# Cross-attention over 16 tiles on one core: first scores later in the step, transpose one step later, x loaded a chunk per step

## The chip, the cores and the metric

The kernel runs on one core of a Trainium2 chip. The core has TensorE (matrix multiplication into PSUM banks), ScalarE (activations), VectorE and GpSimd (elementwise work and reductions) and SyncE, which here only issues DMAs. The engines run their instruction lists side by side and wait for each other on semaphores. The metric is the device time of one execution in microseconds.

## The reference, cut to what matters

```python
q = split_heads(hidden @ w_q); k, v = split_heads(text @ w_k), split_heads(text @ w_v)
out_text = merge(softmax(q k^T / sqrt(32)) v)                    # 120 text keys
k_ip, v_ip = split_heads(ip @ w_k_ip), split_heads(ip @ w_v_ip)  # 8 further keys
out_ip = merge(softmax(q k_ip^T / sqrt(32) + mask_ip) v_ip)      # mask from boxes
out = (out_text + out_ip) @ w_out + b_out + hidden
```

There are 4 batches of 2048 queries with 640 features and 20 heads of 32; everything is float32.

## The kernel before

**Tiling.** The queries are cut into 16 tiles (`TILES`) of 512 (`W`), four per batch. The 20 heads are cut into 5 groups (`G`) of 4 heads (`J`). The work on tile t and group g is called unit (t, g); 80 units in all. `keys_and_values` first computes the keys, values and masks of all batches and puts them in DRAM; `attention` does the rest. Products that need more precision than one pass gives are split into a high and a low part: `x_hi`, `x_lo`, `q_hi`, `q_lo`, `att_hi`, `att_lo`, so a projection of one of 5 feature chunks is three matmuls.

**What happens to a unit.** Its queries are projected (`project`, 15 matmuls). ScalarE rounds them to q_hi (`q_high`), VectorE takes the rest (`q_low`), and three DMAs put them in the rows of `stack`, where mask rows are loaded too. Then the scores are computed a first time, queries on the partitions, in four blocks of 128 queries (`lse_scores` with rt 0 to 3, 4 matmuls each), alternately into two PSUM banks (`l_bank`). VectorE takes each block's maximum and copies the scores of the 8 extra keys (`read_scores`); ScalarE computes the exponentials with their sums (`exps_and_sums`, four activations per block). The bank is free for the block after the next only then. After the last block, `ip_low`, GpSimd's `ip_shift`, ScalarE's `ip_exps`, GpSimd's `ip_sum` handle the extra keys, then `exponents` (VectorE), `logs` (ScalarE) and `shifts` (GpSimd) make each query's logarithm of the sum. `turn` transposes them on TensorE, `copy_rows` (ScalarE) copies them and a DMA adds them to `stack`. The second scores (`score`, two pairs of heads, keys on the partitions) are then already normalised in the exponent: `exps` gives probabilities, `values` multiplies them with V, `att_high` and `att_low` split the result. `output` computes one of 5 output chunks of a tile (15 matmuls), `finish` on VectorE adds bias and residual, and SyncE stores it.

**The order.** All of it is a software pipeline written out by hand. Each engine runs its own `iteration` for every tile, and in it one step for every g. Step (t, g) projects unit (t, g); `earlier(t, g, n)` is the unit n steps before. The step works on a = one unit before (first scores), b = two before (logarithms, transpose), s = four before (second scores, values), and on output chunk o of the tile before or the one before that. So the order in TensorE's step is: score pair 0 of s; projection chunks 0 to 2; score pair 1 of s; block 0 of a; chunks 3 and 4; values of s; block 1 of a; output chunks 0 to 2; block 2 of a; transpose of b; output chunks 3 and 4; block 3 of a. In the fill (tiles 0 and 1) parts are missing: second scores begin at step (0, 4), outputs at (1, 4). After the last tile TensorE runs `finish`, which completes what is left, and the other engines run one more `iteration`.

**SyncE's list.** In step (t, g): store of an output chunk; at the first tile of a batch, keys and values of the group (four DMAs); at g = 1 all five chunks of the next tile's x (`load_x`); mask rows; a residual chunk; q_hi (two DMAs) and q_lo of this unit; the transposed rows of b. It waits in this order, and a DMA behind a wait is issued after it.

**x.** `x_sb` holds one tile. In step g = 4 VectorE (`x_high`) and GpSimd (`x_low`) split the next tile's x, chunk by chunk, as the projections of group 4 free `x_hi` and `x_lo`.

## Time and profile before

| | us |
|---|---|
| median of 3 runs | 1045.81 (1040.33 to 1053.72) |
| the profiled execution | 1043.69 |
| its span, first to last instruction | 1041.9 |
| mean granted TensorE clock, share of full speed | 0.971 |
| DMA queue: bytes, share of 16 engines | 157 MB, 73.3% |

The profile shows one execution. Its page gives busy times per engine, and the trace behind it can be asked for the timeline (every instruction with start and duration), for waits (who waited for whom) and for busy times in chosen stretches. Weight loads (PEld) are shown apart from matmuls (PE) and overlap them. The ends of matmuls are modelled: start-to-start distances are firmer than durations. The span begins with about 87 us of weights, keys and values, which the change doesn't touch.

### The profile page before, as it was taken

The page shows a single profiled execution, that of the slowest core. Times are in us where ns is not written, and L with a number is a line of the kernel's source. Part 1 is how long each engine was busy: PE and PEld are TensorE (multiplying, and loading weights), DVE is VectorE, ACT ScalarE, POOL GpSimd, SP SyncE. Part 2 cuts the span into 40 slices and gives each one's busy share as a digit, 9 for nine tenths or more (in the row PEclk, how much of TensorE's full clock was granted, in tenths as well). Part 3 has the DMA queues.
Part 4 walks back from the last instruction along what each step waited for, and adds up shares of the span by engine and source line. Part 5 has one row for each costly group of instructions (what it writes and reads, how often), then busy time and mean ns, then how long its engine had stood idle before and what let it go on. Part 6 is the DMA issues. An engine that isn't in the chain of part 4 may idle for free. (4 is left out here: it accounts for less than half of the span.)

```text
span 1041.9 us, 17494 instructions
## 1 busy us (share of the span) xinstructions
PE 981.2 (94%) x4995; PEld 720.9 (69%) x4995; DVE 546.5 (52%) x1390; ACT 761.6 (73%) x3149; POOL 254.2 (24%) x641
## 2 busy tenths in 40 slices
PE   8994688999999999999999999999999999999995
PEld 3563555677777677777777777777776777777763
DVE  0411454556564465656564656565664656575521
ACT  0221687878888688888887888888887888888840
POOL 0000141414141141414141414132231424141110
PEclk9997798899999899999999999999999999999998
DMA  9845777687778787778778877868687877778623
GB/s 328 298 177 119 105 97 129 106 172 135 166 130 182 137 173 138 144 160 127 172 142 188 155 169 127 181 120 177 124 171 157 141 171 131 177 128 127 129 64 101
DMA packets 97506, 158.28 MB, mean 152 GB/s; under 512 B 11494, under 2 KB 27235, under 8 KB 97155
## 3 DMA queue, kind: packets, MB, share of 16 engines
q1 hardware_dynamic: 97411, 157.17, 73.3%
q8 instruction: 40, 0.66, 0.3%
q14 instruction: 55, 0.45, 0.2%
HBM read 66.44 MB, written 25.07 MB: 88 GB/s over the span
## 5 line engine op out<-in xcount | busy, mean ns | idle before, releaser
L716 ACT ACTIVATE l_bank<-l_bank,low 128x120 f32<-128x120 f32 x1280 | 430.6, 342 | 26.2 <-DVE ip_s L803 24.6
L799 DVE TENSOR_REDUCE low<-l_bank 128x4 f32<-128x480 f32 x320 | 209.8, 656 | 250.7 <-PE l_bank L546 250.7
L546 PEld LDWEIGHTS l_bank<-kst,stack 101*128 101x128 f32 x1280 | 186.3, 193 | 131.1 <-issue 65.4
L716 ACT ACTIVATION_READ_ACCUMULATOR l_bank<-l_bank,low 128x1 f32 x1280 | 275.7, 215 | 0.0
L546 PE MATMUL l_bank<-kst,stack 101*128 101x128 f32 x1280 | 193.7, 274 | 34.8 <-DMA stack<-q_lo 19.8
L707 ACT ACTIVATE probs<-s_bank 128x1024 f32<-128x1024 f32 x160 | 164.3, 1027 | 29.4 <-PE s_bank L558 29.3
L529 PE MATMUL q_bank<-x_lo,wq_hi 128*128 128x512 f32 x390 | 162.2, 416 | 7.4 <-DMA kst<-coef_r 7.4
L530 PE MATMUL q_bank<-x_hi,wq_lo 128*128 128x512 f32 x390 | 158.1, 405 | 0.0
L531 PE MATMUL q_bank<-x_hi,wq_hi 128*128 128x512 f32 x390 | 157.8, 405 | 0.0
L591 PE MATMUL o_bank<-att_lo,wo_hi 128*128 128x512 f32 x370 | 156.1, 422 | 1.3 <-DVE res L843 1.3
L593 PE MATMUL o_bank<-att_hi,wo_hi 128*128 128x512 f32 x370 | 145.8, 394 | 0.0
L592 PE MATMUL o_bank<-att_hi,wo_lo 128*128 128x512 f32 x370 | 145.7, 394 | 0.0
L905 POOL TENSOR_TENSOR ip_s<-ip_s,low 128x128 f32<-128x128 f32 x80 | 34.3, 429 | 404.6 <-DVE low L809 404.6
L737 ACT ACTIVATE q_hi<-q_bank 128x512 fp32r<-128x512 f32 x78 | 46.6, 597 | 88.2 <-PE q_bank L531 88.2
L558 PE MATMUL s_bank<-stack,kst 105*128 105x512 f32 x320 | 106.1, 413 | 0.0
L934 POOL TENSOR_TENSOR x_lo<-x_sb,x_hi 128x512 fp32r<-128x512 f32 x75 | 95.3, 1287 | 2.5 <-DVE x_hi L791 2.5
L529 PEld LDWEIGHTS q_bank<-x_lo,wq_hi 128*128 128x128 f32 x390 | 76.0, 195 | 22.5 <-DMA kst<-coef_r 7.9
L531 PEld LDWEIGHTS q_bank<-x_hi,wq_hi 128*128 128x128 f32 x390 | 75.8, 194 | 18.1
L570 PE MATMUL pv_bank<-probs,v_now 128*32 128x512 f32 x640 | 87.0, 616 | 0.0
L530 PEld LDWEIGHTS q_bank<-x_hi,wq_lo 128*128 128x128 f32 x390 | 75.9, 195 | 14.5
L843 DVE SCALAR_TENSOR_TENSOR res<-o_bank,bias,res 128x512 f32<-128x512 f32 x75 | 56.3, 751 | 55.0 <-PE o_bank L593 54.8
L593 PEld LDWEIGHTS o_bank<-att_hi,wo_hi 128*128 128x128 f32 x370 | 69.4, 187 | 16.6
(111 smaller groups left out, 1038.0 us busy)
## 6 DMA issues: line engine op xcount, KB each, us to landing
stack<-q_hi SPq DMA_DIRECT2D x160, 256.0 KB
x_sb<-xT SPq DMA_DIRECT2D x80, 256.0 KB, 4.6
stack<-q_lo SPq DMA_DIRECT2D x80, 256.0 KB
res<-xT SPq DMA_DIRECT2D x80, 256.0 KB, 3.3
outT<-res SPq DMA_DIRECT2D x80, 256.0 KB, 3.6
stack<-mask_d SPq DMA_DIRECT2D x80, 40.0 KB
w_a<-wk SPq DMA_DIRECT2D x8, 320.0 KB, 5.8
w_c<-wv SPq DMA_DIRECT2D x1, 2560.0 KB, 13.6
```

What stands on the lines that cost most here:

```text
L529: nc.tensor.matmul(bank[:, :], wq_hi[:, k, cols], x_lo[:, k, :], start=k == 0, stop=False)
L530: nc.tensor.matmul(bank[:, :], wq_lo[:, k, cols], x_hi[:, k, :], start=False, stop=False)
L531: last = nc.tensor.matmul(bank[:, :], wq_hi[:, k, cols], x_hi[:, k, :], start=False, stop=k == G - 1)
L546: last = nc.tensor.matmul(l_bank[rt % 2][:, j * KEYS:(j + 1) * KEYS], stack[0:SCORED, g, j, rt * P:(rt + 1) * P], kst[0:SCORED, j, g, :], ...
L558: last = nc.tensor.matmul(s_bank[:, i, :], kst[:, j, g, :], stack[:, g, j, :], start=True, stop=True)
L591: nc.tensor.matmul(bank[:, :], wo_hi[:, k, cols], att_lo[:, place, :], start=k == 0, stop=False)
L592: nc.tensor.matmul(bank[:, :], wo_lo[:, k, cols], att_hi[:, place, :], start=False, stop=False)
L593: last = nc.tensor.matmul(bank[:, :], wo_hi[:, k, cols], att_hi[:, place, :], start=False, stop=k == G - 1)
L707: nc.scalar.activation(probs[:, 2 * pair:2 * pair + 2, :], s_bank[:, :, :], ACT.Exp).then_inc(exp_done, 1)
L716: last = nc.scalar.activation(text, text, ACT.Exp, bias=low[:, q, 0, j, rt:rt + 1], accum_out=sums[:, q, 0, j, rt:rt + 1])
L799: nc.vector.tensor_reduce(low[:, q, 0, :, rt], scores[:, :, 0:TEXT], AX_X, ALU.max, negate=True).then_inc(low_done, 1)
L934: nc.gpsimd.tensor_tensor(x_lo[:, k, :], x_sb[:, k * W:(k + 1) * W], x_hi[:, k, :].bitcast(F32), ALU.subtract).then_inc(x_lo_done, 1)
```

## The change

What it does: block 0 of a unit moves behind `values` in the next step, block 1 behind the first three output chunks, block 2 to the step's end, and block 3 to the step after, between the first three projection chunks and score pair 1. The transpose moves one step later, just ahead of that last block (unit c, three before). ScalarE, VectorE and GpSimd follow with their part; in ScalarE's step the copy of rows comes ahead of the second exp, and `q_high` behind the last block's sums and `ip_exps`; in VectorE's step `q_low` comes behind the read of block 0, and `exponents` behind `att_low`. Since the extra scores of two units now live at once, `ip_s` gets two halves. SyncE loads one x chunk in each of steps g = 0 to 2 and two at g = 3, and issues the transposed rows' DMA ahead of the q DMAs. `finish` is reordered to match.

```diff
--- before.py
+++ after.py
@@ -339,7 +339,7 @@
     kst = sb("kst", [STACK, J, G, KEYS], F32R)
     v_now = sb("v_now", [KEYS, D])
 
-    ip_s = sb("ip_s", [P, J, RT, IP])
+    ip_s = sb("ip_s", [P, 2, J, RT, IP])
     ip_t = sb("ip_t", [P, J * RT, IP // 2])
     ip_e = sb("ip_e", [P, J, RT, IP])
     low = sb("low", [P, 2, 2, J, RT])
@@ -467,15 +467,16 @@
             def iteration(t, p, b, switch):
 
                 for g in range(G):
-                    now, turned_unit = (t, g), earlier(t, g, 2)
+                    now, turned_unit = (t, g), earlier(t, g, 3)
                     if runs(t - 2, 0):
                         store(t - 2, g)
                     if switch:
                         load_kst(b, t, g)
                         load_v(b, t, g)
-                    if g == 1 and runs(t, 0) and has_next(t):
-                        for k in range(G):
-                            load_x(t + 1, k)
+                    if runs(t, 0) and has_next(t) and g < G - 1:
+                        load_x(t + 1, g)
+                        if g == G - 2:
+                            load_x(t + 1, G - 1)
                     if runs(*now):
                         column = snap(sp, t * W)
                         wait(sp, score_mm, 2 * (G * (t - 1) + g + 1))
@@ -485,6 +486,11 @@
                     tr, mr = (t - 2, g + 2) if g < 3 else (t - 1, g - 3)
                     if runs(tr, mr):
                         load_res(tr, mr)
+                    if runs(*turned_unit):
+                        tb, gb = turned_unit
+                        sp.wait_ge(rows_copied, G * tb + gb + 1)
+                        sp.dma_start(stack[SCORED:STACK, gb, :, :].bitcast(F32), by_row[:, :].bitcast(F32)
+                                     ).then_inc(m_stacked[gb], 16)
                     if runs(*now):
                         half = (p + g) % 2
                         sp.wait_ge(q_hi_done, G * t + g + 1)
@@ -494,11 +500,6 @@
                         sp.wait_ge(q_lo_done, G * t + g + 1)
                         sp.dma_start(stack[DH:2 * DH, g, :, :].bitcast(F32), q_lo[:, half, :].bitcast(F32)
                                      ).then_inc(q_stacked[g], 16)
-                    if runs(*turned_unit):
-                        tb, gb = turned_unit
-                        sp.wait_ge(rows_copied, G * tb + gb + 1)
-                        sp.dma_start(stack[SCORED:STACK, gb, :, :].bitcast(F32), by_row[:, :].bitcast(F32)
-                                     ).then_inc(m_stacked[gb], 16)
 
             sp.dma_start(kst[3 * DH:STACK, :, :, :].bitcast(F32).rearrange("r j g n -> r (j g) n"),
                          coef_r[:, :].bitcast(F32).unsqueeze(1).to_broadcast([COEF, J * G, KEYS])
@@ -597,33 +598,33 @@
 
             def iteration(t, p):
                 for g in range(G):
-                    now, a, b, s = (t, g), earlier(t, g, 1), earlier(t, g, 2), earlier(t, g, 4)
-                    o = out_unit(t, g)
+                    now, a, b = (t, g), earlier(t, g, 1), earlier(t, g, 2)
+                    c, s, o = earlier(t, g, 3), earlier(t, g, 4), out_unit(t, g)
                     half = p if g < G - 1 else 1 - p
                     if runs(*s):
                         score(*s, 0)
                     for k in range(3):
                         project(*now, k)
+                    if runs(*c):
+                        turn(*c)
+                    if runs(*b):
+                        lse_scores(*b, 3)
                     if runs(*s):
                         score(*s, 1)
-                    if runs(*a):
-                        lse_scores(*a, 0)
                     for k in range(3, G):
                         project(*now, k)
                     if runs(*s):
                         values(*s)
                     if runs(*a):
-                        lse_scores(*a, 1)
+                        lse_scores(*a, 0)
                     if runs(*o):
                         output(*o, half, range(3))
                     if runs(*a):
-                        lse_scores(*a, 2)
-                    if runs(*b):
-                        turn(*b)
+                        lse_scores(*a, 1)
                     if runs(*o):
                         output(*o, half, range(3, G))
                     if runs(*a):
-                        lse_scores(*a, 3)
+                        lse_scores(*a, 2)
 
             def last_output(m, k):
 
@@ -652,35 +653,37 @@
                 t, o = TILES - 1, TILES - 2
                 score(t, 1, 0)
                 output(o, 1, 0, range(3))
-                lse_scores(t, 4, 0)
+                turn(t, 2)
+                lse_scores(t, 3, 3)
                 score(t, 1, 1)
-                lse_scores(t, 4, 1)
                 output(o, 1, 0, range(3, G))
                 values(t, 1)
+                lse_scores(t, 4, 0)
+                output(o, 2, 0, range(3))
+                lse_scores(t, 4, 1)
+                output(o, 2, 0, range(3, G))
                 lse_scores(t, 4, 2)
-                output(o, 2, 0, range(3))
+                score(t, 2, 0)
+                output(o, 3, 0, range(3), q_bank, 0)
                 turn(t, 3)
                 lse_scores(t, 4, 3)
-                output(o, 2, 0, range(3, G))
-                score(t, 2, 0)
-                output(o, 3, 0, range(G), q_bank, 0)
                 score(t, 2, 1)
-                output(o, 4, 0, range(3), o_bank, 3)
-                turn(t, 4)
-                output(o, 4, 0, range(3, G))
+                output(o, 3, 0, range(3, G), q_bank, 0)
+                output(o, 4, 0, range(G), o_bank, 3)
                 values(t, 2)
                 score(t, 3, 0)
                 for k in range(2):
                     for m in (2, 3):
                         last_output(m, k)
                 score(t, 3, 1)
+                turn(t, 4)
                 for k in range(2):
-                    for m in (4, 0):
+                    last_output(0, k)
+                values(t, 3)
+                for k in range(2):
+                    for m in (1, 4):
                         last_output(m, k)
-                values(t, 3)
                 score(t, 4, 0)
-                for k in range(2):
-                    last_output(1, k)
                 for m in range(G):
                     last_output(m, 2)
                 score(t, 4, 1)
...
@@ -750,29 +753,30 @@
 
             def iteration(t, p):
                 for g in range(G):
-                    now, a, b, s = (t, g), earlier(t, g, 1), earlier(t, g, 2), earlier(t, g, 4)
+                    now, a, b = (t, g), earlier(t, g, 1), earlier(t, g, 2)
+                    c, s = earlier(t, g, 3), earlier(t, g, 4)
                     q = (p + g) % 2
                     if runs(*s):
                         exps(*s, 0)
                     if runs(*b):
-                        exps_and_sums(*b, 3, q)
-                        ip_exps(*b)
+                        exps_and_sums(*b, 2, q)
+                    if runs(*c):
+                        copy_rows(*c)
                     if runs(*s):
                         exps(*s, 1)
+                    if runs(*b):
+                        exps_and_sums(*b, 3, q)
+                        ip_exps(*b, q)
                     if runs(*now):
                         q_high(*now, q)
+                    if runs(*s):
+                        att_high(*s, p if g == G - 1 else 1 - p)
+                    if runs(*a):
+                        exps_and_sums(*a, 0, 1 - q)
                     if runs(*b):
                         logs(*b)
                     if runs(*a):
-                        exps_and_sums(*a, 0, 1 - q)
-                    if runs(*s):
-                        att_high(*s, p if g == G - 1 else 1 - p)
-                    if runs(*a):
                         exps_and_sums(*a, 1, 1 - q)
-                    if runs(*b):
-                        copy_rows(*b)
-                    if runs(*a):
-                        exps_and_sums(*a, 2, 1 - q)
 
             nc.scalar.preload_act_table_set("natural_log_exp_and_others")
             for k in range(G):
...
@@ -851,29 +855,28 @@
                     q = (p + g) % 2
                     split = g == G - 1 and has_next(t)
                     if runs(*b):
+                        read_scores(*b, 2, q)
+                    if split:
+                        for k in range(2):
+                            x_high(t + 1, k)
+                    if runs(*b):
                         read_scores(*b, 3, q)
                         ip_low(*b, q)
                     if split:
-                        for k in range(3):
+                        for k in range(2, G):
                             x_high(t + 1, k)
                     if runs(*a):
                         read_scores(*a, 0, 1 - q)
-                    if split:
-                        x_high(t + 1, 3)
-                    if runs(*b):
-                        exponents(*b, q)
-                    if split:
-                        x_high(t + 1, 4)
                     if runs(*now):
                         q_low(*now, q)
-                    if runs(*a):
-                        read_scores(*a, 1, 1 - q)
                     if ending and g < G - 1:
                         finish(*o, q_bank if g == 2 else o_bank)
                     if runs(*s):
                         att_low(*s, p if g == G - 1 else 1 - p)
+                    if runs(*b):
+                        exponents(*b, q)
                     if runs(*a):
-                        read_scores(*a, 2, 1 - q)
+                        read_scores(*a, 1, 1 - q)
                     if not ending and runs(*o):
                         finish(*o, o_bank)
 
...
```

## Rows read from the trace of the kernel before

**Rows 1.** The page's busy time, share of the span and instructions of each engine

```profile
PE 981.2 (94%) x4995; PEld 720.9 (69%) x4995; DVE 546.5 (52%) x1390; ACT 761.6 (73%) x3149; POOL 254.2 (24%) x641
```

**Rows 2.** Stretches: length; busy PE, PEld, DVE, ACT, POOL; PEclk; DMA share; GB/s

```profile
86.69:131.14 44.45, 29.31 (x110) 22.72 (x111) 13.73 (x39) 18.16 (x94) 3.83 (x14) 0.73 0.71 118
131.14:187.27 56.13, 45.70 (x222) 31.96 (x222) 28.35 (x80) 45.35 (x199) 16.09 (x40) 0.90 0.73 112
187.27:973.49 786.22, 776.97 (x4131) 585.99 (x4132) 466.35 (x1190) 650.68 (x2732) 228.09 (x560) 0.99 0.78 151
```

**Rows 3.** Timeline of TensorE in one step: start us, us, engine, line, tiles

```profile
504.87 0.67 PE L558 MATMUL s_bank<-stack,kst 105*128 105x512 f32 x2
...
505.38 0.39 PE L529 MATMUL q_bank<-x_lo,wq_hi 128*128 128x512 f32 x1
...
507.48 0.63 PE L558 MATMUL s_bank<-stack,kst 105*128 105x512 f32 x2
...
507.95 0.56 PE L546 MATMUL l_bank<-kst,stack 101*128 101x128 f32 x4
...
508.34 0.44 PE L529 MATMUL q_bank<-x_lo,wq_hi 128*128 128x512 f32 x1
...
509.87 1.07 PE L570 MATMUL pv_bank<-probs,v_now 128*32 128x512 f32 x8
...
510.87 0.66 PE L546 MATMUL l_bank<-kst,stack 101*128 101x128 f32 x4
...
511.37 0.44 PE L591 MATMUL o_bank<-att_lo,wo_hi 128*128 128x512 f32 x1
...
513.51 0.56 PE L546 MATMUL l_bank<-kst,stack 101*128 101x128 f32 x4
...
513.96 0.48 PE L591 MATMUL o_bank<-att_lo,wo_hi 128*128 128x512 f32 x1
...
515.83 0.45 PE L558 MATMUL s_bank<-stack,kst 105*128 105x512 f32 x1
```

**Rows 4.** Waits between 205 and 960: us in total, times, longest us

```profile
PEld l_bank L546 <- DMA stack<-q_lo: 14.1, 12, 3.6
```

**Rows 5.** The same step's timeline on VectorE, ScalarE and SyncE's queue, and three page groups

```profile
508.54 0.66 DVE L799 TENSOR_REDUCE low<-l_bank 128x4 f32<-128x480 f32 x1 [2.13 <-PE l_bank L546]
...
509.12 0.18 DVE L803 TENSOR_SCALAR ip_s<-l_bank 128x32 f32<-128x32 f32 x1
...
508.15 1.03 ACT L707 ACTIVATE probs<-s_bank 128x1024 f32<-128x1024 f32 x1
...
509.98 0.60 ACT L737 ACTIVATE q_hi<-q_bank 128x512 fp32r<-128x512 f32 x1 [0.81 <-PE q_bank L531]
...
511.86 0.61 SPq L495 DMA_DIRECT2D stack<-q_lo  x1
...
L716 ACT ACTIVATE l_bank<-l_bank,low 128x120 f32<-128x120 f32 x1280 | 430.6, 342 | 26.2 <-DVE ip_s L803 24.6
...
L791 DVE TENSOR_SCALAR x_hi<-x_sb 128x512 fp32r<-128x512 f32 x75 | 59.4, 807 | 8.3 <-PE q_bank L531 8.2
...
L934 POOL TENSOR_TENSOR x_lo<-x_sb,x_hi 128x512 fp32r<-128x512 f32 x75 | 95.3, 1287 | 2.5 <-DVE x_hi L791 2.5
```

**Rows 6.** Timeline at the first change of batch: SyncE's queue, then TensorE

```profile
327.82 2.34 SPq L439 DMA_DIRECT2D x_sb<-xT  x5
...
330.96 0.58 SPq L492 DMA_DIRECT2D stack<-q_hi  x1
...
340.39 0.90 PE L546 MATMUL l_bank<-kst,stack 101*128 101x128 f32 x3 [3.17 <-DMA stack<-q_lo]
```

**Rows 7.** Timeline of TensorE: first block of all, and two waits of the ending

```profile
100.94 0.90 PE L546 MATMUL l_bank<-kst,stack 101*128 101x128 f32 x3 [6.81 <-DMA stack<-q_lo]
...
1001.85 0.50 PE L591 MATMUL o_bank<-att_lo,wo_hi 128*128 128x512 f32 x1 [1.30 <-DVE res L843]
...
1016.54 0.51 PE L643 MATMUL o_bank<-att_lo,wo_hi 128*128 128x512 f32 x1 [1.44 <-DVE res L843]
```

More of the change, by code:

```diff
@@ L718, in exps_and_sums, with ip_exps @@
                 last.then_inc(summed_exp, 1)
-            def ip_exps(t, g):
+            def ip_exps(t, g, q):
                 act.wait_ge(ip_sub_done, G * t + g + 1)
                 wait(act, ip_summed, G * t + g)
-                nc.scalar.activation(ip_e[:, :, :, :], ip_s[:, :, :, :], ACT.Exp).then_inc(ip_exp_done, 1)
+                nc.scalar.activation(ip_e[:, :, :, :], ip_s[:, q, :, :, :], ACT.Exp).then_inc(ip_exp_done, 1)
             def logs(t, g):
@@ L801, in read_scores @@
                 if rt == 0:
-                    wait(dve, ip_exp_done, u)
-                nc.vector.tensor_scalar(ip_s[:, :, rt, :], scores[:, :, TEXT:], 1.0, None, ALU.mult
+                    wait(dve, ip_exp_done, u - 1)
+                nc.vector.tensor_scalar(ip_s[:, q, :, rt, :], scores[:, :, TEXT:], 1.0, None, ALU.mult
                                         ).then_inc(lse_read, 1)
@@ L809, in ip_low @@
                 nc.vector.tensor_reduce(low[:, q, 1, :, :].rearrange("p j r -> p (j r)"),
-                                        ip_s[:, :, :, :].rearrange("p j r n -> p (j r) n"), AX_X, ALU.max, negate=True
+                                        ip_s[:, q, :, :, :].rearrange("p j r n -> p (j r) n"), AX_X, ALU.max, negate=True
                                         ).then_inc(ip_low_done, 1)
@@ L903, in ip_shift @@
                 pool.wait_ge(ip_low_done, u + 1)
-                flat = ip_s[:, :, :, :].rearrange("p j r n -> p (j r) n")
+                flat = ip_s[:, q, :, :, :].rearrange("p j r n -> p (j r) n")
                 nc.gpsimd.tensor_tensor(flat, flat, low[:, q, 1, :, :].rearrange("p j r -> p (j r)").unsqueeze(2)
```

## The prediction

> **What bounds the kernel now.** I read the page's busy times first: TensorE 94% busy, ScalarE 73%, VectorE 52% [rows 1]. A matmul's end is modelled, so a high share alone proves little; what settles it is the start-to-start timing of one step. I name a step by the unit (t, g) it projects. In the middle of the kernel one step runs from its first score pair to the next one's, 504.87 to 515.83: 10.96 us, with no wait printed on any TensorE row [rows 3]. Seventy such steps, from 187.27 to 973.49, would take 767.2; they took 786.2 [rows 2]. So 19.0 us are lost there. The waits of that stretch name a single kind: `lse_scores` waiting for the q_lo DMA, 14.1 us in 12 events on the weight loads [rows 4]; the rest is the slower clock and drain around those events.
>
> The wait is produced like this. A unit's first block of scores stands behind the first nine projections of the next step (507.95, that is 3.1 into it). Its last operand is issued at 511.86, 7.0 into the step before, and is used at 507.95 + 10.96 = 518.91: the DMA has 7.05 us [rows 3, 5]. An ordinary step fits into that. Where a new batch starts, SyncE issues key and value tiles and then all five x chunks at 327.82, so the q DMAs are issued at 330.96 only, and the block waits 3.17 us until 340.39 [rows 6]. Without the wait the block would have begun at about 337.1, its step at 334.0 and the step before at 323.0; q_hi is ready 5.7 into a step (509.98 + 0.60 less 504.87), at 328.7: 2.2 us of lateness are SyncE's list, the rest is the 1.25 MB of x in the rings.
>
> Two more stretches are looser than a step: the fill, 86.69 to 187.27, at a mean clock of 0.73 and then 0.90 [rows 2], with a wait of 6.81 us for the first q DMA; and the ending, 973.49 to 1041.9, with one-off waits of 1.30 at 1001.85 and 1.44 at 1016.54 [rows 7].
>
> **The new step, laid out with the old durations.** No engine gets or loses an instruction; only order, and one buffer, change. From [rows 3], by starts: score pair to projections 0.51; nine projections 2.10; score pair to block 0.47; block to next group 0.39 to 0.40 (0.50 right behind `values`); six projections 1.53; `values` 1.00; nine output matmuls 2.14, six with a block 1.87; the transpose 0.05 (513.51 + 0.40 to 513.96). New order, from 0: score pair; projections 0.51; transpose 2.61; last block (unit b) 2.66; score pair 3.06; projections 3.57; `values` 5.10; first block (unit a) 6.10; outputs 6.60; block 8.74; outputs 9.13; block 10.60; next score pair 11.00. The one difference is a second score pair followed by projections (0.51 for 0.47): **step 11.00 instead of 10.96, +2.8 us over 70 steps**.
>
> Does another engine fit under 11.00? A block's scores reach VectorE 0.59 after the block starts and ScalarE about 1.4 after it (508.54, 509.12 + 0.18); four exponentials with sums take about 1.34 (342 ns each, the next beginning a little before one ends), a pair of scores reaches ScalarE after 0.67 and takes 1.03, about 0.93 of it before the next can begin; q_hi is ready 1.64 after the six projections begin and occupies about 0.5 [rows 5]. ScalarE: exp of pair 0 at 0.71; sums of the third block 1.64 to 3.0; copy of rows 2.97; exp of pair 1 at 3.77, ending 4.80; sums of the last block 4.70; the small exponential 6.03; q_hi 6.34; att_hi 6.83; sums of the first block 7.62 to 9.0; logs about 9.1; sums of the second block 10.3 to 11.65. The next exp may begin at 11.71, so the ring closes with 0.06 to spare, and the exp behind it has 0.6 more. `values` needs the exp that ends at 4.80 and stands at 5.10: **0.2 to 0.3 us of margin, where before it was 0.7** (509.18 to 509.87). VectorE: third block 0.47, last 3.26, first 6.80, q_lo 7.6, att_lo 8.15, exponents 8.8 to 9.5, second block 9.5, the output 10.8. In the x step its five `x_high` pieces (0.81 us each) lie in 1.4 to 3.0 and 4.45 to 6.8, before the first block needs it. GpSimd's `x_low` pieces (1.29 each) stand behind the small shift, the small sums and the shifts of unit b; the last three run from 10.5 to 14.4, and TensorE asks for the last at 11.00 + 4.27 = 15.3. All of it is cover I count at nothing; without it each piece would cost its own 0.7 to 0.8 in a step.
>
> **What happens to the waits.** SyncE issues q_lo at about 8.2 instead of 7.0 (q_hi is 1.2 later), and the block stands 3.0 later, so the DMA has 17.1 - 8.2 = 8.9 us, 1.85 more. The x loads are spread: one 256 KB chunk a step, two in the fourth. At a batch start SyncE's list ahead of q shrinks by four issues (2.34 / 5 = 0.47 each, 1.9 us) and 1 MB leaves the rings there [rows 6]. The largest wait, 3.17, is covered by 1.85 + 1.9 alone. The transpose's DMA now stands ahead of the q DMAs on SyncE; what it waits for, the copy of rows, ends at 3.25 and q_hi at 6.9, so it holds nothing, and its reader is the score pair of the next step. I take all DMA waits of the middle as gone: 70 x 11.00 = 770.0 against 786.2, **-16.2 us**.
>
> **Fill.** Before, the projections of unit (0,1) were cut by the first block, which waited 6.81 us for its DMA until 100.94 [rows 7]; now all fifteen run before it. From there: first block 100.3 to 100.9, the third waits for the first block's sums (4.3 later with nothing else between), projections of (0,2) near 105, those of (0,3) near 115, and the first score pair of step (0,4), by the same laying out, at 123.7; it was at 131.14 [rows 2]: **-7.4**. Bounds: -3 if the clock stays at the lower level in that stretch, -9 if not one projection runs there. From (0,4) to (1,3) no outputs exist yet and the step is a chain: first block, its sums, third block. Laid out: 10.05 us where VectorE's exponents push the second block's sums back; 9.7 without that. The five steps took 56.13 [rows 2], now 50.25 plus 0.5 for x_lo of the third and fourth chunk: **-5.4**, bounds -8 and 0.
>
> **Ending.** `finish` gets one more block and a transpose, moved there from the last step (+0.45). The outputs of (14,2) need the bank that VectorE frees after reading the first block: 8.3 instead of 6.6, +1.7, for the 1.30 that goes. The outputs that waited 1.44 until 1016.54 for VectorE now follow `values` directly, without the score pair that stood between, and wait 0.7 longer [rows 7]; smaller ones 0.45. **+2.0**, bounds 0 and +5.
>
> Sum: -16.2 - 7.4 - 5.4 + 2.0 = -27.0, on the execution's own 1043.69 (span 1041.9): 1016.7. The three runs' median is 2.1 higher, 1045.81, so **1019 us**; its own range 1009 to 1026.
>
> **Rivals.** (1) *The last exp becomes the wait.* `values` has only 0.2 to 0.3 of margin. If copy of rows or the sums before it are 0.5 later than laid out, each of 71 steps loses about 0.25: 18 us, 1037. For it: ScalarE's ring closes with 0.06. Against it: 0.6 of slack between that ring and this exp.
> (2) *The fill gives nothing.* The chain from first to third block bunches TensorE's idle time (2 to 3 us in one piece instead of two shorter ones), and the clock stays low for parts of tiles 0 and 1, as it did before (0.73 and 0.90: at half speed for 54% of 44.5 and 20% of 56.1 us, which cost 12 and 5.6) [rows 2]. Then the -12.8 goes to about zero: 1031. The Trainium skill has a rule here, in "TensorE: Matmul & The Clock Gate", section "A second HAM failure mode: psum-queue depth-cycling": short idle times between matmul groups that cycle through PSUM banks make the clock go up and down. The clock of 0.90 in that stretch agrees; by that rule the order that groups a unit's blocks would come out at 1031.
> (3) *The order costs more than it frees.* Only the five large waits go (about 12 us), and group changes cost 0.15 a step: no change, 1041.
> (4) *Slower: q_lo behind the block.* On VectorE q_lo now follows the read of the first block, which itself waits for the q DMA of the unit before. That is a closed ring: block, read 1.4, q_lo 0.7, DMA, block. It decides once issue to landing of q_lo exceeds 8.9 us; then every microsecond more is paid in every step and isn't recovered in the next. At 9.6 it costs 50 us: 1069. For it: DMA busy at 0.78 of the time [rows 2], and at a batch start landing took over 9. Against it: the five chunks in a burst are gone, and ordinary steps need less than 7.05.
>
> **Chances.** Forecast 0.60, rival 1 0.13, rival 2 0.13, rival 3 0.10, rival 4 0.04. What a measurement of this kernel tells from no change is about 2%: under 1024.9 is faster, above 1066.7 slower. The forecast's range lies nine tenths below 1024.9; with a little of rival 2 and 3, faster gets 0.60, slower the 0.04 of rival 4, the same 0.36. Leaving out rival 4, half of rival 3 and the tails, the range that holds 8 in 10 is 1009 to 1037.
>
> **What would show it.** Right: step starts 11.0 apart; no wait for stack<-q_lo after 187; first score pair of (0,4) near 124 and of (1,4) near 175; q_lo issued 8.2 into a step. Rival 1: waits on `values` for probs in every step. Rival 2: a granted clock under 0.9 between 100 and 180. Rival 4: waits for q_lo in most steps, with the gaps between steps over 11. I am wrong above all if group changes on TensorE cost something else in their new neighbourhood, since 0.1 us in a step is 7 us.

## The result and the profile after

| | before | after |
|---|---|---|
| median of 10 runs, us | 1045.94 (1037.85 to 1055.46) | 1035.2 (1033.12 to 1036.6) |
| ratio | | 0.990, 95% interval 0.987 to 0.993 |
| span of the profiled execution | 1041.9 | 1033.6 |

The change gained 10.7 us, 1.0%. The prediction had laid out a gain of 27 us and a time of 1019 us. TensorE's busy time on the page is the same as before, against [rows 1]:

```profile
PE 981.8 (95%) x4995; PEld 724.9 (70%) x4995; DVE 519.5 (50%) x1390; ACT 754.0 (73%) x3149; POOL 253.3 (25%) x641
```

Here is where the 8.3 us between the two spans went. The stretches are busy times by window (columns as in [rows 2]): from the first projection to the first score pair of step (0,4), from there to that of (1,4), to that of (15,4), to the end.

```profile
86.69:126.84 40.15, 26.38 (x106) 21.23 (x106) 13.58 (x39) 17.67 (x90) 3.84 (x14) 0.80 0.85 135
126.84:186.78 59.94, 50.39 (x220) 37.10 (x221) 26.98 (x78) 44.56 (x187) 15.84 (x39) 0.78 0.65 100
186.78:962.20 775.42, 774.08 (x4132) 584.41 (x4132) 440.63 (x1191) 642.74 (x2735) 227.36 (x562) 1.00 0.82 153
962.20:1033.60 71.40, 56.05 (x267) 40.34 (x266) 21.31 (x52) 29.89 (x110) 5.78 (x21) 0.92 0.36 92
```

Set against [rows 2] and the same stretches there, length by length:

| stretch | before | after | difference | laid out |
|---|---|---|---|---|
| tile 0, to (0,4) | 44.45 | 40.15 | -4.3 | -7.4 |
| five steps, (0,4) to (1,3) | 56.13 | 59.94 | +3.8 | -5.4 |
| seventy steps | 786.22 | 775.42 | -10.8 | -16.2 |
| ending | 68.41 | 71.40 | +3.0 | +2.0 |
| sum | | | -8.3 | -27.0 |

The middle is calm. This is TensorE's timeline of one step, in the form of [rows 3]: score pair, transpose, last block, score pair, `values`, first block, third block, next score pair.

```profile
497.94 0.68 PE L559 MATMUL s_bank<-stack,kst 105*128 105x512 f32 x2
...
500.56 0.27 PE L580 MATMUL t_bank<-idn,by_query 128*128 128x128 f32 x1
...
500.59 0.64 PE L547 MATMUL l_bank<-kst,stack 101*128 101x128 f32 x4
...
501.07 0.68 PE L559 MATMUL s_bank<-stack,kst 105*128 105x512 f32 x2
...
503.08 1.07 PE L571 MATMUL pv_bank<-probs,v_now 128*32 128x512 f32 x8
...
504.07 0.66 PE L547 MATMUL l_bank<-kst,stack 101*128 101x128 f32 x4
...
508.56 0.56 PE L547 MATMUL l_bank<-kst,stack 101*128 101x128 f32 x4
...
508.96 0.44 PE L559 MATMUL s_bank<-stack,kst 105*128 105x512 f32 x1
```

The starts are 0, 2.62, 2.65, 3.13, 5.14, 6.13, 10.62 and 11.02; laid out were 0, 2.61, 2.66, 3.06, 5.10, 6.10, 10.60 and 11.00. The other engines of that step, the second exp on ScalarE and two DMAs on SyncE's queue, against [rows 5]:

```profile
501.79 1.03 ACT L710 ACTIVATE probs<-s_bank 128x1024 f32<-128x1024 f32 x1 [0.59 <-PE s_bank L559]
...
501.22 0.58 SPq L492 DMA_DIRECT2D stack<-by_row  x1
...
506.55 0.60 SPq L501 DMA_DIRECT2D stack<-q_lo  x1
```

The second exp ends at 502.82 and `values` starts at 503.08: a margin of 0.26, inside the 0.2 to 0.3 laid out, and no wait. The q_lo DMA is issued 8.6 into the step (8.2 laid out). No first block of the middle waits for it any more; the 14.1 us of [rows 4] are gone.

The trouble lies ahead of the middle. First TensorE's third block of a step of tile 1 with the wait ahead of it, then busy times of steps (0,4) to (1,4):

```profile
161.93 1.12 PE L547 MATMUL l_bank<-kst,stack 101*128 101x128 f32 x4 [1.91 <-ACT l_bank L719]
...
126.84:138.88 12.04, 10.13 (x44) 7.55 (x45) 7.33 (x18) 7.82 (x31) 4.43 (x8) 0.78 0.53 79
138.88:151.24 12.36, 10.45 (x46) 7.66 (x46) 4.55 (x14) 9.19 (x39) 5.31 (x10) 0.76 0.58 89
151.24:162.84 11.60, 9.69 (x46) 7.12 (x46) 5.27 (x17) 9.19 (x39) 2.25 (x9) 0.81 0.69 101
162.84:175.16 12.32, 10.41 (x45) 7.62 (x46) 4.55 (x14) 9.19 (x39) 1.59 (x7) 0.76 0.58 88
175.16:186.78 11.62, 9.71 (x46) 7.14 (x46) 5.28 (x17) 9.19 (x39) 2.26 (x9) 0.81 0.88 146
186.78:200.44 13.66, 13.66 (x60) 10.34 (x61) 8.34 (x22) 10.04 (x44) 5.64 (x12) 0.79 0.67 93
```

The wait is 1.91 us in one piece in each of these steps, and the granted clock is 0.76 to 0.81: 38 to 48% of each step at the lower of the two levels. Steps of 11.6 to 12.4 us stand where 10.05 was laid out, and (1,4), which has all its work and no wait, still takes 13.66.

More rows belong to the difference. The middle has one wait left for a DMA, at the second change of batch: the score pair that opens step (8,4) waits for the transposed rows, whose DMA was issued in step (8,3). (The expectation of `rows_first` calls this place the step behind (8,2).)

```profile
569.94 0.59 SPq L492 DMA_DIRECT2D stack<-by_row  x1
...
576.56 0.73 PE L559 MATMUL s_bank<-stack,kst 105*128 105x512 f32 x2 [1.34 <-DMA stack<-by_row]
```

In the ending, the two waits that the prediction had placed, against [rows 7]:

```profile
981.71 0.50 PE L592 MATMUL o_bank<-att_lo,wo_hi 128*128 128x512 f32 x1 [1.51 <-DVE res L847]
...
1004.57 0.50 PE L644 MATMUL o_bank<-att_lo,wo_hi 128*128 128x512 f32 x1 [2.10 <-DVE res L847]
```

### The profile page after: what moved, and what is told of

Same layout as the page of the kernel before. It is cut to its first block, busy times and chain, and to the rows that moved or that the text cites. A ratio compares the mean times of both kernels' runs of the same rounds, so it can differ in the third digit from the quotient of the medians.

```text
span 1033.6 us, 17494 instructions
## 1 busy us (share of the span) xinstructions
PE 981.8 (95%) x4995; PEld 724.9 (70%) x4995; DVE 519.5 (50%) x1390; ACT 754.0 (73%) x3149; POOL 253.3 (25%) x641
## 4 chain that ended last, share of the span: by engine, by line
PE 85%; DMA 4%; ACT 1%; DVE 1%; SPq 1%; issue 0%; DVEq 0%
PE l_bank L547 14%; PE q_bank L530 9%; PE q_bank L531 9%; PE q_bank L532 9%; PE o_bank L592 9%; PE o_bank L594 8%; PE o_bank L593 8%; PE s_bank L559 8%; PE pv_bank L571 8%; DMA stack<-by_row 1%; DMA outT<-res 1%; ACT l_bank L719 1%; PE t_bank L580 1%; DMA stack<-q_lo 1%; DVE low L803 0%
## 5 line engine op out<-in xcount | busy, mean ns | idle before, releaser
L719 ACT ACTIVATION_READ_ACCUMULATOR l_bank<-l_bank,low 128x1 f32 x1280 | 266.8, 208 | 0.0
L547 PEld LDWEIGHTS l_bank<-kst,stack 101*128 101x128 f32 x1280 | 182.8, 195 | 110.0 <-issue 65.2
L547 PE MATMUL l_bank<-kst,stack 101*128 101x128 f32 x1280 | 198.5, 280 | 22.4 <-ACT l_bank L719 14.7
L710 ACT ACTIVATE probs<-s_bank 128x1024 f32<-128x1024 f32 x160 | 164.3, 1027 | 67.2 <-PE s_bank L559 60.3
L592 PE MATMUL o_bank<-att_lo,wo_hi 128*128 128x512 f32 x370 | 153.5, 415 | 1.5 <-DVE res L847 1.5
L559 PE MATMUL s_bank<-stack,kst 105*128 105x512 f32 x320 | 111.2, 429 | 2.2 <-DMA stack<-by_row 2.2
L937 POOL TENSOR_TENSOR x_lo<-x_sb,x_hi 128x512 fp32r<-128x512 f32 x75 | 98.1, 1325 | 0.0
L592 PEld LDWEIGHTS o_bank<-att_lo,wo_hi 128*128 128x128 f32 x370 | 70.0, 189 | 12.5 <-DVE res L847 2.4
```

Of the source, the lines that this page charges most:

```text
L547: last = nc.tensor.matmul(l_bank[rt % 2][:, j * KEYS:(j + 1) * KEYS], stack[0:SCORED, g, j, rt * P:(rt + 1) * P], kst[0:SCORED, j, g, :], ...
L559: last = nc.tensor.matmul(s_bank[:, i, :], kst[:, j, g, :], stack[:, g, j, :], start=True, stop=True)
L592: nc.tensor.matmul(bank[:, :], wo_hi[:, k, cols], att_lo[:, place, :], start=k == 0, stop=False)
L710: nc.scalar.activation(probs[:, 2 * pair:2 * pair + 2, :], s_bank[:, :, :], ACT.Exp).then_inc(exp_done, 1)
L719: last = nc.scalar.activation(text, text, ACT.Exp, bias=low[:, q, 0, j, rt:rt + 1], accum_out=sums[:, q, 0, j, rt:rt + 1])
```

## The experiments

Each ran beside the kernel before on the same chip. The kernel before varied from chip to chip (medians 1042 to 1051), so I compare stretches of traces first, and medians of the edited kernels second. Each stretch is from one execution.

### Spreading x alone, and the order alone

`x_spread_only` is the kernel before with this edit and no other; `x_burst` is the changed kernel with it undone.

```diff
-                    if g == 1 and runs(t, 0) and has_next(t):
-                        for k in range(G):
-                            load_x(t + 1, k)
+                    if runs(t, 0) and has_next(t) and g < G - 1:
+                        load_x(t + 1, g)
+                        if g == G - 2:
+                            load_x(t + 1, G - 1)
```

> The kernel before with one part of the change alone: x loaded a chunk per step (two in the fourth); every engine's order stays as before. If SyncE's late list and the burst of 1.25 MB are what made the first block wait (3.17, 2.45 and 1.76 us at the three changes of batch, with the slower clock behind them), these waits nearly go and the middle falls from 786 to about 771 us: 1031 us in all, ratio 0.986. If the place of the first block is what counts (its DMA has only 7.05 us, and now a chunk of x stands in four steps of five), small waits of 0.1 to 0.5 us appear in many steps and the time stays at 1040 to 1050.

Measured 1035.9 us (1027.2 to 1038.5), ratio 0.994 (0.990 to 0.998). The five steps from (0,4) to (1,3), and the middle:

```profile
133.75:193.23 59.48, 51.27 (x221) 37.08 (x222) 28.05 (x80) 45.09 (x194) 16.17 (x40) 0.78 0.70 104
193.23:965.74 772.51, 770.64 (x4132) 583.72 (x4132) 467.40 (x1190) 650.91 (x2733) 228.02 (x560) 1.00 0.81 154
```

The middle takes 772.5 instead of 786.2: the first theory holds. Moving four x chunks alone gains 13.7 us there, more than the whole change got (10.8). The waits that stay (0.35 and 0.93 us are the largest on TensorE) are rare. The rest of the median is lost in the fill, where this trace shows a clock of 0.78 although the order of work is the one of before, whose trace had 0.90.

Against the kernel before on the same chip this one gains 6.2 us (0.6%), the whole change 10.7 (1.0%), and the two intervals overlap: what the new order adds to the spreading in all is not shown by the medians. The ten executions of this kernel fall in two groups, too: seven at 1034 to 1039 us with a mean clock of 0.965 to 0.969, three at 1027 to 1029 with 0.978 and 0.979. The ten of the changed kernel all lie at 1033 to 1037 with 0.970 or 0.971. Only an execution of the slower group was traced here.

> The changed kernel with that part undone: all five chunks of x in step g = 1 again, all orders as changed. If the later place of the first block alone covers the late DMAs (8.9 us instead of 7.05), only the largest wait leaves a rest of 1 to 1.5 us: 1036 to 1038 us. If spreading was what freed the steps, waits for the q DMA of 1 to 3 us are back at the changes of batch, with a slower clock behind them: 1041 to 1046 us.

Measured 1058.4 us (1057.3 to 1059.9), ratio 1.020 (1.014 to 1.026): outside both forecasts, and slower than either kernel. TensorE's waits between 186 and 960, and SyncE's queue at the first change of batch:

```profile
PE s_bank L558 <- DMA stack<-by_row: 18.5, 13, 3.8
...
324.04 2.33 SPq L439 DMA_DIRECT2D x_sb<-xT  x5
...
327.18 0.59 SPq L491 DMA_DIRECT2D stack<-by_row  x1
```

Thirteen waits, 18.5 us, and all of them are for a DMA that neither forecast named: the 32 KB of transposed rows. In the changed kernel's quiet step it has the least time: it is issued 3.3 into the step (501.22) for a score pair at 11.0, 7.7 us, where q_lo has 8.5. The burst now stands ahead of it, in SyncE's list and in the rings. At this change of batch it is issued 7.9 into its step. The next kernel takes that apart.

> The changed kernel with all five x chunks in step g = 1 again, but issued behind the DMA of the transposed rows. In the kernel with the burst ahead of it (1058 us) a score pair waited 0.5 to 3.8 us for that DMA in every x step and none for q. If the rows' DMA is hurt by standing behind 1.25 MB in the rings, these waits vanish. Then it shows what the later first block covers: q stands behind the burst with 8.9 us of time against the 6.3 to 7 it needs alone, so it waits 0 to 1.5 us in ordinary x steps and 1 to 3 at a change of batch: 1036 to 1045 us. If the rows' DMA is merely slow by itself, its waits stay at 0.5 us and more and the time at 1050 or above.

```diff
                     if runs(*turned_unit):
                         ...
                         sp.dma_start(stack[SCORED:STACK, gb, :, :].bitcast(F32), by_row[:, :].bitcast(F32)
                                      ).then_inc(m_stacked[gb], 16)
+                    if g == 1 and runs(t, 0) and has_next(t):
+                        for k in range(G):
+                            load_x(t + 1, k)
```

Measured 1032.5 us in one run. TensorE's one large wait of the middle, and two steps of tile 0 and 1:

```profile
335.63 0.55 PE L546 MATMUL l_bank<-kst,stack 101*128 101x128 f32 x3 [2.33 <-DMA stack<-q_lo]
...
127.47:137.29 9.82, 7.84 (x47) 5.61 (x46) 7.85 (x21) 8.92 (x39) 4.53 (x9) 1.00 0.95 126
...
157.63:169.69 12.06, 10.15 (x45) 7.38 (x46) 4.54 (x14) 9.20 (x39) 1.58 (x7) 0.78 0.51 107
```

Every wait for the rows is gone, and q waits only at changes of batch, 2.33 us at one and 0.21 at another. So the later place of the first block does carry a burst of 1.25 MB, as the prediction had it; in the new order it is the place of the rows' DMA behind the loads that made the spreading necessary. In single traces, the later block with the rows first is about enough, and so is spreading alone in the old order (772.5 in the middle). The later block alone is not (`x_burst`).

> The changed kernel with the spread x loads issued behind the transposed rows' DMA, and laid out as two chunks at g = 0 and one each at g = 1 to 3. The one wait of the middle for that DMA (1.34 us in the step behind (8,2)) should be gone and no other appear: the middle, from the first score pair of (1,4) to that of (15,4), takes 70 x 11.016 = 771.1 us plus what the slower clock adds in (1,4), so 773.8 instead of 775.4. Rival: the wait comes from the keys' and values' DMAs of the change of batch ahead of it, then waits of 0.5 to 1.5 us stay in some step with g = 1 to 4 of tiles 4, 8 or 12.

Measured 1033.2 us in one run; the middle took 773.8 (184.98 to 958.80), with no wait printed on a matmul, and the 1.34 us of the changed kernel did not come back. This kernel also loads two chunks at g = 0 and one at g = 3, where the changed kernel loads two at g = 3, the step of that wait: the order and the lighter step are not told apart, and it was one wait in one trace. The number is the one laid out: 70 x 11.016 = 771.1 and 2.65 for (1,4) at a lower clock (13.66 for 11.02).

### The fill

> The changed kernel with 8 useless matmuls (512 columns, about 1.9 us at the full clock) into an unused bank ahead of the third block of steps (0,4) to (1,3), where TensorE stood idle for 1.91 us in one piece. They are extra work. Theory: the idle piece brings the clock down for about half of each of these steps, and that costs the 12.0 us a step against the 10.05 laid out. Then the clock there is 1.0, the steps take 10.1 to 10.6 us, step (1,4) falls from 13.7 to about 11.1, and the whole takes 1024 to 1027 us although work was added. Rival: the chain first block, sums, third block, and SyncE or VectorE behind it, takes 11.5 us or more at any clock; then nothing is gained or the steps get longer: 1034 to 1040 us.

```diff
+            def busy(bank, n):
+                for _ in range(n):
+                    nc.tensor.matmul(bank[:, :], wo_hi[:, 0, 0:P], wo_hi[:, 1, 0:W], start=True, stop=True)
...
                     if runs(*o):
                         output(*o, half, range(3, G))
+                    if (t, g) == (0, 4):
+                        pe.wait_ge(q_lo_done, 4)
+                    if (t, g) == (0, 4) or t == 1 and g < 4:
+                        busy(o_bank, 8)
                     if runs(*a):
                         lse_scores(*a, 2)
```

Measured 1026.6 us (1022.9 to 1027.6), ratio 0.988 (0.982 to 0.994), with 40 matmuls more than the changed kernel. That is 8.6 less than its 1035.2, but on a chip where the kernel before was 3.8 faster; the traces tell more. From (0,4) to the end of (1,4) this one takes 63.2 us, the changed kernel's 73.6. Steps (0,4), (1,0), (1,1), (1,3), (1,4):

```profile
127.40:139.11 11.71, 11.70 (x53) 8.46 (x53) 6.91 (x17) 7.82 (x31) 4.15 (x7) 0.81 0.50 76
139.11:149.15 10.04, 9.93 (x54) 6.77 (x54) 4.87 (x16) 8.91 (x39) 5.66 (x11) 1.00 0.78 115
149.15:159.01 9.86, 9.68 (x54) 6.95 (x54) 4.87 (x16) 8.91 (x39) 1.94 (x8) 1.00 0.75 111
...
168.87:179.57 10.70, 9.86 (x55) 6.99 (x54) 5.71 (x18) 9.29 (x42) 2.57 (x10) 1.00 1.00 165
179.57:190.63 11.06, 11.06 (x59) 8.36 (x60) 7.81 (x21) 9.51 (x43) 5.34 (x10) 1.00 0.76 111
```

From the second of these steps on the clock is 1.00, steps take 9.86 to 10.04, and (1,4) 11.06. That is the 9.7 to 10.05 laid out for them. Step (1,3) takes 10.70, since the score pair behind it waits 0.67 us for the rows' DMA. The first step still runs at 0.81, behind a tile 0 that ran at 0.80. The chain was right, its clock was not. Two steps of `burst_behind_rows` show the same without useless work: 9.82 (above) and 10.06 us at a clock of 1.00.

> As the kernel with 8 useless matmuls, but with 2 (about 0.5 us), so that 1.4 us of the idle piece stay. If the clock's fall depends on how long TensorE stands idle, the granted clock in steps (0,4) to (1,3) lies between 0.78 and 1.0 and the steps between 10.1 and 12.0. If the chain is the bound, the steps stay at 12.0.

Measured 1027.5 us in one run. Steps (1,0) to (1,3):

```profile
138.69:151.02 12.33, 10.93 (x48) 7.84 (x48) 4.55 (x15) 9.19 (x39) 5.31 (x10) 0.76 0.58 89
151.02:162.22 11.20, 9.80 (x48) 6.97 (x48) 4.87 (x16) 9.19 (x39) 1.93 (x8) 0.85 0.67 100
162.22:172.32 10.10, 8.56 (x48) 6.07 (x48) 5.11 (x17) 8.91 (x39) 2.09 (x9) 0.97 0.77 113
172.32:183.29 10.97, 9.57 (x47) 6.81 (x48) 4.72 (x16) 9.19 (x39) 1.76 (x7) 0.87 0.89 151
```

With 1.4 us of idle time left, these steps show 0.76, 0.85, 0.97 and 0.87, and lengths from 10.1 to 12.3. Two steps of `burst_behind_rows` above show 1.00 and 0.78 with the whole 1.91 us in both. So the piece of idle time doesn't force the lower clock in every step. With 1.91 us a low level, once there, stayed up to (1,4) in all four traces; with 1.4 us it came back. What sets the level at this size stays open. `x_spread_only`, with the pieces of 0.6 and 1.1 us of the old order, was low in all five steps of its trace and the kernel before in three, so the old order can fall as well. But its fill may fall less often: three of ten executions of `x_spread_only` had the higher mean clock, and none of ten of the changed kernel.

> The kernel before with the spread x loads and 3 and 4 useless matmuls in the two idle pieces (0.58 and 1.06 us) of steps (0,4) to (1,3); they are extra work. If the clock is what makes these steps 11.6 to 12.2 us long in the kernel with the spread alone (granted 0.77 to 0.80), they fall to 10.9 to 11.1 here, the 10.87 that the kernel before shows where its clock was 1.0, and no lower, since its chain of blocks is longer: 5 to 6 us less than the 1035.9 there, 1029 to 1031 us. The changed order with the same filling took 9.9 a step; so its gain in the fill over the old order is 5 us once the clock is held.

Measured 1029.8 us (1026.2 to 1032.7), ratio 0.982 (0.975 to 0.988). Steps (1,0) and (1,2), and the waits of these steps:

```profile
142.42:153.49 11.07, 9.76 (x54) 6.60 (x53) 5.14 (x15) 8.86 (x40) 2.85 (x8) 1.00 0.72 102
...
164.55:175.52 10.97, 9.75 (x54) 6.60 (x53) 5.14 (x15) 8.86 (x40) 1.93 (x7) 1.00 0.71 103
...
PE l_bank L547 <- DMA stack<-q_lo: 4.6, 4, 1.2
```

The length, 10.97 to 11.07, and the total are as expected, but the reason I gave is not the one. With the clock at 1.00 it is not the chain of blocks that ends last: the first block waits for q_lo by 1.1 to 1.2 us in each of the four steps (1,0) to (1,3). In the new order it stands later, no such wait is left, and there the step is 9.86. So about 1.1 us a step is what the new order gives in tile 1, if the clock is held; that it is the later first block, and nothing else of the order, is argued from the wait. The five steps together take 55.57 us here and 52.17 in `fill_busy`, 3.4 less and not the 5 expected, since there the first ran at 0.81 and one waited for the rows.

### Everything together, and a theory that fell

> The changed kernel with four things: 8 useless matmuls in steps (0,4) to (1,3) as before (1026.6 us alone); useless matmuls in tile 0 too, where TensorE waits for the first q DMA (20), for the one of (0,2) (8) and ahead of each third block (7); x loads spread behind the rows' DMA; and in the ending the outputs of chunk 4 and the score pair of (15,4) ahead of those of chunk 1, which wait 2.10 us for VectorE. By the clock theory the first score pair of (0,4) comes at 123 to 124 instead of 127, the middle loses its 1.2 and 0.5 us waits, the ending loses 1.5 to 2.1: 1026.6 - 3 - 1.7 - 2 = 1020 us, between 1018 and 1022. If the clock in tile 0 isn't held by it or the useless work delays the blocks, tile 0 stays at 127 or gets longer: 1023 to 1027.

```diff
+                    if t == 0 and g in (1, 3):
+                        busy(pv_bank, 20 if g == 1 else 8)
                     if runs(*a):
                         lse_scores(*a, 0)
...
+                    if t == 0 and 0 < g < 4:
+                        busy(pv_bank, 7)
                     if runs(*a):
                         lse_scores(*a, 2)
...
                 values(t, 3)
                 for k in range(2):
-                    for m in (1, 4):
-                        last_output(m, k)
+                    last_output(4, k)
                 score(t, 4, 0)
+                for k in range(2):
+                    last_output(1, k)
```

Measured 1017.7 us (1017.4 to 1017.8), ratio 0.969 (0.964 to 0.974): faster than both kernels, and just under the range of 1018 to 1022 that was expected. The four stretches:

```profile
86.62:125.82 39.20, 36.06 (x154) 28.97 (x155) 12.68 (x37) 16.61 (x83) 3.38 (x13) 0.87 0.83 134
125.82:175.07 49.25, 48.65 (x263) 34.56 (x262) 27.11 (x79) 44.52 (x195) 16.05 (x40) 1.00 0.79 123
175.07:946.43 771.36, 771.22 (x4132) 582.38 (x4132) 440.94 (x1192) 642.44 (x2735) 227.81 (x563) 1.00 0.81 154
946.43:1015.90 69.47, 56.25 (x267) 40.41 (x266) 21.30 (x52) 29.89 (x110) 5.77 (x21) 0.92 0.37 94
```

Tile 1 takes 49.25, the middle 771.36 (the 70 x 11.016 with a rest of 0.2), the ending 69.47, 1.9 less than after, with the wait of 2.10 gone. Only tile 0 falls short: 39.2 us, where the prediction had 37.0 and this run's forecast, 123 to 124, comes to 36.4 to 37.4. Its clock was not held, either. It is 1.00 from 92.7 to 105, but behind the wait of the first block of (0,1) it stands at 0.50 for 6.5 us, useless matmuls among them:

```profile
110.27 1.85 PE L547 MATMUL l_bank<-kst,stack 101*128 101x128 f32 x8 [1.79 <-DMA stack<-q_lo]
...
110.50:117.00 6.50, 6.50 (x22) 5.63 (x22) 3.32 (x11) 3.29 (x18) 0.78 (x4) 0.50 1.04 156
```

`rows_first`, with the same loads and no useless matmul, took 39.45 for this stretch; so the 49 of them in tile 0 can hardly have given more than the 0.25 us between the two traces.

> The kernel with the four things (best_new, 1017.7 us) and one more: in tile 0 VectorE makes q_lo of a unit ahead of reading the first block of the unit before. In best_new the clock is held in tile 0 and the first score pair of (0,4) still comes 39.2 us after the first projection, where 37.0 had been laid out. Theory: tile 0 is bound by a ring, not by the clock: first block, its read, q_lo of the next unit, its DMA, next first block (100.8 to 110.3 us, 9.5). With q_lo ahead of the read the q_lo DMA of (0,1) is issued at 99.1 instead of 102.9, the block of (0,1) stands right behind the projections at 108.5 instead of 110.3, and the score pair comes 36.5 to 37.5 us after the first projection; 1015 to 1016 us in all. Rival: the DMAs of the keys, values and q themselves (134 GB/s in that stretch) set the pace; then the first block still waits until 110 and nothing is gained: 1017 to 1018.

```diff
                     ...
+                    if t == 0:
+                        q_low(*now, q)
                     if runs(*a):
                         read_scores(*a, 0, 1 - q)
-                    if runs(*now):
+                    if t != 0 and runs(*now):
                         q_low(*now, q)
```

Measured 1016.4 us (1013.3 to 1018.3), ratio 0.968 (0.961 to 0.975). The median lies between the two forecasts and on another chip than that of `best_new`, and the trace is of the slowest of the four, 1018.3; so the trace decides, for that execution. The q_lo DMA of (0,1), the block that reads it, and busy times from 97 us on:

```profile
99.31 0.59 SPq L501 DMA_DIRECT2D stack<-q_lo  x1
...
110.53 0.68 PE L547 MATMUL l_bank<-kst,stack 101*128 101x128 f32 x2 [1.88 <-DMA stack<-q_lo]
...
97.00:101.00 4.00, 3.14 (x15) 2.28 (x13) 0.00 (x0) 0.00 (x0) 0.00 (x0) 1.00 1.13 129
...
105.00:110.50 5.50, 3.65 (x18) 2.70 (x16) 1.77 (x6) 3.95 (x20) 0.96 (x4) 1.00 1.13 143
```

The DMA was issued at 99.31, 3.6 us before its place in `best_new` (102.89), and the block still waited until 110.53; the score pair of (0,4) came 39.3 us after the first projection, as before. The ring theory falls for this block. The rival fits up to there: the DMA share is 1.11 to 1.13 from 97 to 110.5, and q_lo took 11.2 us to land where in `best_new` it took 7.4. In tile 0 q, x and the keys and values of every group are transferred at once, and an earlier issue brought no earlier landing. Behind 110.5 the share is 1.04 to 117 with a clock of 0.51 again, so how much of the remaining 2.2 us is due to the DMAs and how much to the clock isn't told apart. Moving one of these transfers out of that stretch wasn't tried.

## Why the prediction was wrong, point by point

**The step.** Right to 0.02 us: 11.016 for 11.00, the starts above, the margin of 0.26 on the second exp, no new wait on another engine. Rivals 1 and 4 did not come, nor rival 3 with its 0.15 a step.

**The waits of the middle.** Right in kind: the q waits of [rows 4] are gone in the changed kernel. The prediction gave 16.2 for it and 10.8 came. Of the 5.4, 1.1 is the step's 0.016 in 70, 2.65 the low clock in (1,4), and 1.5 the wait for the rows ahead of (8,4).

The 2.65 goes back to a reading of the kernel before. The 19.0 us that the middle lost before were put down to the waits for q and what surrounds them, but 2.5 of them stood in (1,4), at a low clock and without a wait, and 70 steps of 11.00 counted them as gained:

```profile
187.27:200.70 13.43, 13.43 (x61) 10.17 (x61) 7.75 (x21) 9.33 (x41) 8.53 (x12) 0.80 0.71 94
```

The wait for the rows is a step that failed. "It holds nothing, and its reader is the score pair of the next step" looked at whom the rows' DMA holds back, and not at what holds it: four key and value loads and two x chunks issued before it in that step. Issued at 569.94, 5.9 into the step instead of 3.3, it held the score pair until 576.56. `x_burst` shows the size this can reach, 18.5 us, and `burst_behind_rows` that it goes when the rows stand first.

**The fill.** This is the step that failed, and most of the miss: 12.3 of 18.7 us. The sum took durations of the full clock for a stretch whose own rows, 0.73 and 0.90 in [rows 2], said that it isn't held there. In tile 1 the five steps were laid out at 10.05 us; the changed kernel shows 12.0 at a clock of 0.76 to 0.81, and 9.86 to 10.04 once it stands at 1.00 with useless matmuls (10.70 where the rows made TensorE wait). The chain of the term was right, its clock was not. Rival 2 named just this, with "the -12.8 goes to about zero", and it went to -0.5; I gave it 0.13. Its reason was half right: it had the idle time in one piece as the cause, but the old order with its two shorter pieces can fall as well (0.78 in `x_spread_only`). The traces agree with the rule it quoted from the Trainium skill ("TensorE: Matmul & The Clock Gate", section "A second HAM failure mode: psum-queue depth-cycling"): the clock goes up and down in both orders, 0.80 to 1.00 in these steps before, 0.78 to 1.00 in `burst_behind_rows`.

In tile 0, 4.3 came of 7.4. The layout held up to the projections of (0,3), "near 115" and measured 115.16. The 3.1 us were lost behind them, where TensorE waited twice for DMAs: the first block of (0,2) for q_lo, and the score pair of (0,4) for the rows, 0.90 us until 126.84.

```profile
121.80 1.11 PE L547 MATMUL l_bank<-kst,stack 101*128 101x128 f32 x8 [2.38 <-DMA stack<-q_lo]
```

So in tile 0 "the third waits for the first block's sums" is not all that ends last. With the rows ahead of x both waits are gone (`rows_first`) and the stretch is only 0.7 shorter, 39.45 at a clock of 0.73. No run shows what it takes with the clock held, since `best_new` did not hold it there.

**The ending.** +3.0 for +2.0. Both large waits are where they were placed: 1.51 for 1.7 and 2.10 for 1.44 + 0.7. The clock of this stretch is 0.92, where before it was 0.95 in the same stretch: 16% of 71.4 us at the lower level for 10% of 68.4, 4.6 us more of it, which can cost up to 2.3 us. That is enough for the rest of 1.0, but no run tells the two apart.

**The range.** It held the time, 1035.2 in 1009 to 1037, only because it reached to rival 2; the forecast's own range of 1009 to 1026, the point of 1019 and the 0.60 for faster did not stand. The 10.8 us in the middle, which are all of the gain between the two traces and more, do not need the new order: the spreading alone gives 13.7 there.

## What to carry to other kernels

A new order laid out by starts from one quiet step held here to 0.02 us for the step and 0.07 for each start, but only where the granted clock was the one of that step: read the clock of each stretch first, and price the ones below 1.0 apart. When a DMA is given more time by moving its reader, look for the DMA that has the least time in the new order, and issue it first. If TensorE waits for a chain in the fill, a few matmuls into a free bank can be worth more than they cost: 40 of them took six steps from 73.6 to 63.2 us here, while 49 in tile 0 gave next to nothing. And run the parts of a change apart: the simplest one, the spread loads, gave more in the middle (13.7 us) than the whole (10.8).

## What was not expected of the hardware

The level of the clock in a fill with idle pieces of 1.4 to 1.9 us is not fixed: steps with the same wait of 1.91 us show 1.00 and 0.78 in one execution (`burst_behind_rows`), and take 9.82 and 12.06 us. In that trace and in those of the changed kernel, `x_burst` and `rows_first` the level, once low, stayed low up to (1,4). With useless matmuls of weights against weights in the place of the wait, the clock stood at 1.00 in all these steps of `fill_busy`, `best_new` and `ring_open` but the first of `fill_busy`; behind a wait of 1.79 us in tile 0 they themselves ran at 0.50.
